# A Mamba-style first stage on eight cores: decay differences accumulated in PSUM by TensorE instead of scanned by VectorE

### What is the reference?

```python
A_cumsum = cumsum(A, axis=-1)                 # dA per token and head
L        = exp(segsum(A))                     # exp(sum of A over j+1..i), 0 above the diagonal
Y_diag   = einsum('bclhn,bcshn,bhcls,bcshp->bclhp', C, B, L, x)
decay_states = exp(A_cumsum[..., -1:] - A_cumsum)
states   = einsum('bclhn,bhcl,bclhp->bchpn', B, decay_states, x)
...
Y_off    = einsum('bclhn,bchpn,bhcl->bclhp', C, new_states, exp(A_cumsum))
y = (Y_diag + Y_off) + x * D
y = y * silu(z)
return u + y @ out_proj_w.T
```

### What was edited?

- `DA`: instead of transposing `da`, PE multiplies it by the triangular `le`, which gives cumulative sums; the high and low rows are `cum`, and ACT writes their negative, `less_cum`.
- `EL` n now covers one chunk and four heads. PE accumulates in one bank: `never` (a mask of -1e30 above the diagonal) through an fp32r identity, 512 columns; minus the sum at s, 512 columns; and for each head the sum at l, 128 columns. ACT's Exp reads the bank and writes `el`. `ET` is one matmul on `cum` and an Exp from the bank. Both kinds of scan, the masking of G, `diag` and `gd` are gone.
- `M` multiplies `el` by G, which is read from its PSUM bank.
- POOL makes `skip` = x * D, and PE adds it into `yd`'s bank with four fp32 128x128 matmuls per chunk.
- The list of steps is rearranged: M and ST come ahead of Y, the low parts of the weights are made in two parts (`WL`), `a` is made in a step `RA` just ahead of Y; on ACT the squares of B and C go around softplus, and the split of the weight pieces 3 to 6 goes behind NORM's `bt` and `ct`. Seven banks go round, and bank 7 holds first `cum` and then G.

```diff
+            for n in range(2):
+                yield "EL", n
             yield "BC", 0
-            for h in range(2, H1):
-                yield "EL", h
-            for t in range(NT):
-                yield "G", t
+            for n in range(2, 4):
+                yield "EL", n
+            yield "G", 0
+            yield "WL", 0
+            for n in range(4, 2 * NT):
+                yield "EL", n
+            yield "M", 0
...
                     if what == "NORM":
-                        split_hi(range(FIRST, len(PIECES)))
                         act.wait_ge(sems["bc_rstd"], 1)
...
+                        split_hi(range(FIRST, len(PIECES)))
                     if what == "DA":
                         act.wait_ge(sems["da_turned"], 1)
+                        act.activation(da_hi[:, :], cum_bank[0:2 * E2, :], ACT.Copy).then_inc(sems["da_hi"], 1)
+                        act.wait_ge(sems["cum"], 1)
+                        act.activation(less[:, :], cum[:, :], ACT.Copy, scale=-1.0).then_inc(sems["less"], 1)
...
+                    if what == "EL":
+                        act.wait_ge(sems["el_full"], t + 1)
+                        chunk, heads_ = group(t)
+                        act.activation(el[:, chunk, heads_, :],
+                                       bank_of("el", t)[:, :].rearrange("p (h l) -> p h l", h=HEADS), ACT.Exp)\
+                           .then_inc(sems["el"], 1)
...
                     if what == "M":
+                        dve.wait_ge(sems["g_full"], 1)
+                        dve.wait_ge(sems["el"], 2 * t + 2)
+                        dve.tensor_tensor(el[:, t, :, :], el[:, t, :, :],
+                                          g_bank[:, t * P:(t + 1) * P].unsqueeze(1).broadcast_to([P, H1, P]), ALU.mult)\
+                           .then_inc(sems["m"], 1)
...
                     if what == "EL":
                         out = claim(pe, "el", t)
                         pe.wait_ge(route_const.s_sel, 1)
+                        pe.wait_ge(sems["sel"], 2)
+                        pe.wait_ge(sems["less"], 1)
+                        pe.wait_ge(sems["const"], 6)
+                        chunk, heads_ = group(t)
+                        tokens = slice(chunk * P, (chunk + 1) * P)
+                        pe.matmul(out[:, :], ident_r[:, :], never[:, :].unsqueeze(1).broadcast_to([P, HEADS, P]),
+                                  start=True, stop=False, skip_group_check=True)
+                        pe.matmul(out[:, :], less[:, tokens], sel[:, heads_, :].rearrange("p h l -> p (h l)"),
+                                  start=False, stop=False, skip_group_check=True)
+                        for i in range(HEADS):
+                            ins = pe.matmul(out[:, i * P:(i + 1) * P], sel[:, heads_.start + i, :], cum[:, tokens],
+                                            start=False, stop=True, skip_group_check=True)
+                        ins.then_inc(sems["el_full"], 1)
...
                         out = claim(pe, "yd", t)
+                        pe.wait_ge(sems["skip"], t + 1)
+                        for f in range(KI):
+                            pe.matmul(out[:, f * P:(f + 1) * P], skip(t)[:, f * P:(f + 1) * P], ident[:, :],
+                                      start=f == 0, stop=False, skip_group_check=True)
```

More of the change, by code:

```diff
@@ L1715, in mamba, with skip @@
         FIRST = 3
[L1717 to L1719 removed]
+        def skip(t):
+            return (un, uT)[t // 2].rearrange("p a n -> p (a n)")[:, t % 2 * INNER:(t % 2 + 1) * INNER]
         def heads(ap):
@@ L1725, in by_feature, with group @@
             return ap.rearrange("p (k l) -> p k l", k=KI)
[L1727 to L1731, removed]
+        HEADS = H1 // 2
+        def group(n):
+            return n // 2, slice(n % 2 * HEADS, (n % 2 + 1) * HEADS)
         with nc.Block() as block:
@@ L1851, in _, with squares @@
                 act.activation(rows[:, 2, :], rows[:, 2, :], ACT.Exp).then_inc(sems["sp_act"], 1)
+                def squares(tiles):
+                    for t in tiles:
+                        act.wait_ge(sems["dt_raw"], t + 1)
+                        for j in range(2):
+                            if 2 * t + j:
+                                act.wait_ge(sems["bc_sum"], 2 * t + j)
+                            act.activation(junk, bank_of("bcd", t)[:, j * STATE:(j + 1) * STATE], ACT.Square,
+                                           accum_out=norm[:, t, j:j + 1]).then_inc(sems["bc_sum"], 1)
                 for what, t in steps():
@@ L1860, in _ @@
                         split_hi(range(1, FIRST))
-                        act.wait_ge(ident_ready, 3)
-                        scaled_ident(range(H1 // 4))
-                    if what == "DT":
+                    if what == "BCD" and t == 0:
+                        squares([0])
                         act.wait_ge(sems["dt_raw"], NT)
@@ L2003, in _ @@
                         ins.then_inc(sems["da"], 1)
-                    if what == "DECAY":
-                        split_lo(range(FIRST, len(PIECES)))
+                    if what == "WL":
+                        split_lo(range(FIRST + 2 * t, FIRST + 2 * t + 2))
+                    if what == "RA":
                         dve.wait_ge(sems["rstd"], HALVES + 1)
@@ L2143, in _ @@
-                        pe.matmul(out[:, 0:P], bT[:, tok], cT[:, tok], start=True, stop=True).then_inc(sems["g_full"], 1)
+                        out = g_bank
+                        pe.wait_ge(sems["cT"], 1)
+                        pe.wait_ge(sems["bT"], 1)
+                        for t_ in range(NT):
+                            chunk = slice(t_ * P, (t_ + 1) * P)
+                            ins = pe.matmul(out[:, chunk], bT[:, chunk], cT[:, chunk], start=True, stop=True,
+                                            skip_group_check=True)
```

165 lines of the change are left out of this document (64 added, 101 removed).

### What does the profiler show before the change?

How to read it: one execution, slowest core, us unless ns; L and a number is a source line. 1 busy time by engine, 2 the same in 40 slices (tenths; PEclk the granted TensorE clock), 3 DMA queues, 4 the chain that set the end, 5 groups by cost and what they waited for, 6 DMA issues and landing times. The chain is left out here.

```text
span 271.7 us, 4266 instructions; the slowest of 8 cores (269.9 to 271.7 us)
## 1 busy us (share of the span) xinstructions
PE 234.0 (86%) x1459; PEld 189.2 (70%) x1459; DVE 187.4 (69%) x376; ACT 159.1 (59%) x313; POOL 146.8 (54%) x174
## 2 busy tenths in 40 slices
PE   7959179997669989689899899988999799999991
PEld 7848047675546667557668545466999799999990
DVE  3946999799737899987647523365437966777753
ACT  5683195722563786675545898846596175566521
POOL 5262508977630877656693254483772456687102
PEclk9997757999799999799999999999999869889998
DMA  6896000000000000000079920000006544460001
GB/s 158 254 348 235 0 1 0 4 0 0 0 4 1 1 0 0 0 4 0 0 177 326 320 111 0 2 0 2 2 0 168 149 148 109 154 204 2 0 2 39
DMA packets 3333, 19.88 MB, mean 73 GB/s; under 512 B 1008, under 2 KB 1264, under 8 KB 2032
## 3 DMA queue, kind: packets, MB, share of 16 engines
q1 hardware_dynamic: 3312, 19.61, 23.7%
HBM read 19.34 MB, written 0.26 MB: 72 GB/s over the span
## 5 line engine op out<-in xcount | busy, mean ns | idle before, releaser
L86 PE MATMUL ffn_bank<-ffn_xT_hi,all_w_lo 128*128 128x256 f32 (+2 forms) x136 | 40.8, 300 | 0.0
L320 POOL TENSOR_TENSOR all_w_lo<-all_w,third_w_hi 128x512 fp32r<-128x512 f32 x16 | 22.4, 1432 | 14.9 <-ACT third_w_hi L316 14.9
L320 POOL TENSOR_TENSOR all_w_lo<-all_w,ffn_w_hi 128x512 fp32r<-128x512 f32 x16 | 22.0, 1408 | 14.5 <-ACT ffn_w_hi L316 14.5
L86 PEld LDWEIGHTS ffn_bank<-ffn_xT_hi,all_w_lo 128*128 128x128 f32 (+1 forms) x136 | 27.2, 200 | 0.5
L437 ACT ACTIVATE ffn_h_hi<-ffn_h 128x512 fp32r<-128x512 f32 x16 | 10.1, 632 | 28.5 <-DVE ffn_h L519 28.5
L1299 POOL TENSOR_TENSOR ffn_h_lo<-ffn_h,ffn_h_hi 128x512 fp32r<-128x512 f32 x14 | 19.0, 1354 | 8.8 <-ACT ffn_h_hi L1353 8.7
L84 PE MATMUL ffn_bank<-ffn_xT_hi,ffn_w_hi 128*128 128x256 f32 x64 | 19.5, 305 | 1.7 <-DVE ffn_h L519 1.7
L891 POOL TENSOR_TENSOR attn_at<-attn_at,attn_tri 128x256 f32<-128x256 f32 (+1 forms) x12 | 10.9, 918 | 17.7 <-ACT attn_at L951 17.7
L522 DVE TENSOR_TENSOR ffn_h_lo<-ffn_h,ffn_h_hi 128x512 fp32r<-128x512 f32 x16 | 11.7, 734 | 11.2 <-ACT ffn_h_hi L437 11.2
L85 PE MATMUL ffn_bank<-ffn_xT_lo,ffn_w_hi 128*128 128x256 f32 x64 | 19.3, 302 | 0.0
L84 PE MATMUL ffn_bank<-ffn_xT_hi,third_w_hi 128*128 128x256 f32 x64 | 18.2, 285 | 0.7 <-DVE ffn_xT_lo L250 0.7
(11 more groups left out here) (373 smaller groups left out, 789.3 us busy)
## 6 DMA issues: line engine op xcount, KB each, us to landing
all_w<-w SPq DMA_DIRECT2D x8, 1536.0 KB, 9.3
all_w<-w SPq DMA_DIRECT2D x1, 3216.0 KB, 19.2
attn_staged<-w SPq DMA_DIRECT2D x3, 512.0 KB, 8.7
all_w<-w SPq DMA_DIRECT2D x1, 1024.0 KB, 21.8
all_x<-x SPq DMA_DIRECT2D x2, 256.0 KB, 3.5
attn_staged<-w SPq DMA_DIRECT2D x1, 280.0 KB, 5.4
out<-all_x SPq DMA_DIRECT2D x2, 128.0 KB, 2.0
all_carry<-carry SPq DMA_DIRECT2D x1, 0.5 KB, 10.7
```

The source lines that it names most:

```text
L86: return pe.matmul(out, w_lo, x_hi, start=False, stop=stop, skip_group_check=True)
L320: return eng.tensor_tensor(self.lo[:, at, cols], self.staged[:, at, cols], self.hi[e % len(self.hi)][:, cols], ALU.subtract)
```

### How long did it take before?

| | us |
|---|---|
| median of 3 runs | 272.92 (272.56 to 273.17) |
| the profiled execution's own time | 273.48 |
| its span on core 0, the slowest | 271.7 |
| spans of the 8 cores | 269.9 to 271.7 |
| PE busy | 234.0 (86%) |
| DVE busy | 187.4 (69%) |
| ACT busy | 159.1 (59%) |
| POOL busy | 146.8 (54%) |
| mean granted TensorE clock, 8 cores | 0.927 to 0.941 |

### What did the forecast say?

DVE's scans were taken to bound the first stage, with PE waiting, then rounds through DVE, ACT and PE. Gains of 1.3 and 2.15 made 3.4 us: 272.92 to 269.5 us, range 267.4 to 272.7.

### Did it help?

New time over old: 0.9844, so faster.

| | before | after |
|---|---|---|
| median, us | 273.05 (272.56 to 284.66, 4 runs) | 268.62 (268.53 to 268.68, 4 runs) |
| ratio to before | | 0.9844 [0.9824, 0.9863] |
| profiled execution, its own time | 273.48 | 268.58 |
| span of the slowest core | 271.7 (core 0) | 266.9 (core 3) |

The execution of 284.66 us was disturbed and is not in the ratio.

What follows compares the result with a forecast made beforehand.

Steps and rivals of the forecast that it cites:

- When the decays start: ACT's queue before the first decay group: reordered work delays `da_hi` from 22.05 to 24.2 us, first group on PE at 26.4.
- PE to z: PE's stream from the first decay group at 26.4 us through groups, transposes, G, ET and a state to z at 39.1.
- a low stretch of 3.7 us: PE after its idle wait of over 5 us: runs at 1.2 GHz from 26.4 to about 30.1 us.
- DVE is late next: DVE before the first output: M, states, then four `a` at 0.71 us each hold `y2` until 50.9 instead of 49.6.
- The rounds: Three further per-chunk rounds through DVE, ACT and PE up to the last `y_lo`: 13.95 us against 16.1, 2.15 gained.
- `y_lo` at 1.0 us in each round: DVE's `y_lo` in the per-chunk rounds, priced at 1.0 us each time.
- Behind the last `y_lo`: End of the first stage, V and two norms: claimed the same before and after, so no gain there.
- One-head matmuls at the fp32 price: Rival on PE's decay groups: four matmuls cost 1.0 instead of 0.44 us per group, total 272.7; chance 0.18.
- `a` not slowed: Rival on DVE before `y2`, or cheaper groups: 0.37 us per `a`, 1.3 us more gained, 268.2; chance 0.14.
- PE's waits in place of DVE's in the rounds: Rival: rounds 2 and 3 stay as long as before since `skip` precedes `yd`; 2.15 us lost, 271.6; chance 0.08.
- The clock staying low: Rival on PE from the decay groups on: 1.2 GHz persists, 6.1 us later, 275.6, a loss from 4.7 on; chance 0.13.
- The sum of 3.4: Total gain forecast for the program: 1.3 us up to the first `y_lo` plus 2.15 in the rounds after it.

### Why was the prediction right, and where it missed?

**When the decays start** was right in its cause, and half a microsecond too late in its size. Counted from ACT's first square, `da_hi` was predicted at 10.35 us and came at 9.73, the first group at 12.55 and came at 12.11; on core 3 the last square ended 3.5 us behind the first one's start, where the prediction took 4.1. Putting the split back gave 3.0 us, so this reordering is the change's largest loss.

**PE to z** seems exact, 12.8 us (26.32 to 39.12) for a predicted 12.7, but the start of z is a weak mark: 0.43 us of the state ahead of it shows behind that start. At the end of z the mean is 45.10 for a predicted 44.6. With the clock held, the way from the first group to the end of z is 16.48 us (10.50 + 5.98), and the prediction's terms at full clock make 16.5 (11.0 + 5.5), so these were right. The term that was mis-sized is the clock: it cost 2.3 us in the mean, where a low stretch of 3.7 us cost 1.7 by those terms; it lasted 6.0 us on core 3. From the end of z to the first full `yd` it then took 4.62 for 5.0. The group (0.91, predicted 0.90) and the one-head matmul (0.10, predicted 0.11 between bounds of 0.064 and 0.25) were right, and so was that the mask is on the path.

**DVE is late next** held: `a` ends just ahead of the first `y2` and moving it away gained 1.0 in the stage. PE had 1.5 us in hand on core 3 (first `yd` full at 50.75, `y2` at 52.24), 1.3 was predicted. `a` took 0.65, not 0.71. `y2` came at 51.20, not 50.9, which is the same to 0.1 us when counted from the squares (36.98, predicted 37.05): the sooner start, the dearer clock and the cheaper way behind z came out even. The prediction had weighed a rule of the Trainium skill (GPSIMD Engine Reference, Specifications), that GpSimd contends for SBUF ports with VectorE's 2-port modes and its instructions of two SBUF inputs. The runs agree on both sides of it: `a` takes 0.35 with POOL idle and 0.65 to 0.90 beside it, `y_lo` 0.68 and 0.98, and M, with its second input in PSUM, takes 1.2 with POOL's multiplication beside it (47.80 on core 3) and without. That `a` runs in such a mode is taken from its slowing; no row shows it.

**The rounds** were undersized as a gain: 2.66 for 2.15. The term that missed most is `y_lo` at 1.0 us in each round: in rounds 1 and 2, as in the first `y_lo` ahead of them, nothing of POOL's runs beside it, and it takes 0.68. The rounds were 3.97, 4.86 and 4.60 on core 3 for 4.2, 5.05 and 4.7.

**The reason given for that gain was incomplete.** The prediction put it to M2, M3 and two states leaving the rounds. They do leave them, but with both put back between the outputs the first output comes 2.9 us sooner and the stage ends within 0.2 us of where it did; that order is neutral. What is left as the source is the work that went away: DVE's scans, which PE waited for before, and POOL's additions of `gd` beside the first `y_lo` (1.98 us before, 0.69 now), less what PE's groups, the late start and the clock cost. This follows from the traces and from the parts that were put back one by one; no run takes out the scans alone.

**Behind the last `y_lo`** the prediction said "the same before and after", and that was wrong: 0.56 us fewer in the mean, as PE's pause ahead of the last V became shorter and the clock held. It was among the marks of a miss, stages behind that change by more than 0.5 us, and it just crossed it.

**The rivals.** One-head matmuls at the fp32 price: excluded by 0.10 us. `a` not slowed: excluded by 0.65. PE's waits in place of DVE's in the rounds: partly so, since PE is continuously busy from the `yo` to the end of V in rounds 2 and 3, but at less than before's length. The clock staying low: it didn't last to group 7, yet it was the nearest to coming true. It cost up to 3.0 us on a core, and on no core the 4.7 from which it decides.

The sum of 3.4 then misses by 0.2 at the first `y_lo`, 0.5 in the rounds and 0.56 in the tail, of which the total shows 0.9.

### What carries over to other kernels?

When a change opens a pause on PE ahead of PE-bound work, price the pause itself, and fill it: here twenty idle matmuls bought 2.3 us, and once the pause was shorter, two held the clock. Where they don't end ahead of the work that PE waits for, they cost time themselves. When a reordering hangs a chain behind a semaphore from POOL, look for what used to fill that wait, and leave it there; work that nobody waits for (`a`) belongs into the idle time that the change opens on its engine rather than into the last free place in the list. And a landmark that agrees to 0.1 us isn't yet a confirmation: a start that came 0.4 us sooner and a clock that cost 0.6 more cancelled here, and the recorded start of a matmul can lie ahead of the end of the one before it.

### What did the hardware show that was not expected?

- Leaving out 16 matmuls didn't make the program faster. After a pause of 2.93 us ahead of the first V, the rounds were 14.1 to 15.3 us on cores 0 to 3 and 12.5 on cores 4 to 7, in one execution. Idle matmuls made all eight the same, 13.24.
- Shorter pauses dropped the clock too, and on some cores only. Ahead of the last V, 1.59 us left V at 1.52 or 1.53 on all eight cores; 2.01 us (M and the states between the outputs) put it at 2.59 to 2.73 on four of them; 2.47 to 2.49 us (the kernel before) at 1.53 on two and at 1.71 to 2.73 on six.
- After a pause of 4.6 us, the same work took 12.08 to 13.45 us on the different cores, and 10.49 or 10.50 on all of them with the clock held. The Trainium skill (TensorE: Matmul & The Clock Gate, Part 1: The HAM clock gate) says that the monitor runs free of the kernel, so that the slow stretch differs from run to run; this spread agrees with it.
- 0.56 us fewer in the mean at the end of a stage did not show in the total, which was 0.9991 [0.9975, 1.0007] of before; the interval allows both the whole gain and none.
